# An equivariant message stage with its edge records copied to PSUM by VectorE, and its dot product reduced from PSUM

### Which function is being tuned?

```python
s1 = s @ W_up_s * MUL ** (-0.5)                      # node table: 32 scalars, 3 x 32 vector parts
v1 = jnp.einsum('nmi,mk->nki', v, W_up_v) * MUL ** (-0.5)
ss, vs, yv = s1[senders], v1[senders], edge_sh[:, 1:4]
m_v_tp = ss[:, :, None] * yv[:, None, :]
m_s_tp = jnp.einsum('emi,ei->em', vs, yv) * INV_SQRT3   # the dot over the three directions
h = jax.nn.silu(radial_embedding @ W_r1 * RADIAL_DIM ** (-0.5))
w_ss, w_vs, w_vt, w_st = jnp.split(h @ W_r2 * RADIAL_DIM ** (-0.5), 4, axis=1)
m_s = jnp.concatenate([ss * w_ss, m_s_tp * w_st], axis=1)
m_v = jnp.concatenate([vs * w_vs[:, :, None], m_v_tp * w_vt[:, :, None]], axis=1)
S = jax.ops.segment_sum(m_s, receivers, num_segments=n) * inv      # and V likewise from m_v
```

### Which lines change?

VectorE copies each group's 64 record values a slot from SBUF into PSUM; the harmonics and the receivers' places are read from there by VectorE, while ScalarE's copy for TensorE stays. The product of vectors and harmonics is written to PSUM, in one buffer in place of two. The two additions over the three directions become one reduction. The ramp of the one-hot is read from SBUF in place of PSUM, and the one-hot comes behind the finish in the order of the step, the new copy ahead of it.

```diff
--- before.py
+++ after.py
@@ -1080,11 +1080,11 @@
         species = ph.sbuf("species", [LANES, BLOCKS])
         gathered = software_dma_sems(nc, m, ph, DEEP)
         (index_ready, onehot_ready, record_ready, record_turned, turned_ready, hidden_summed, hidden_ready,
-         weights_made, products, product_ready, dot_begun, dot_ready, messages_ready, summed, first_added, added,
+         weights_made, products, product_ready, dot_ready, messages_ready, summed, first_added, added,
          cleared) = (
             ph.sem(x) for x in ("index_ready", "onehot_ready", "record_ready", "record_turned", "turned_ready",
                                 "hidden_summed", "hidden_ready", "weights_made", "products", "product_ready",
-                                "dot_begun", "dot_ready", "messages_ready", "summed", "first_added", "added",
+                                "dot_ready", "messages_ready", "summed", "first_added", "added",
                                 "cleared"))
         index = ph.sbuf("index", [SLOTS, DEEP, GROUP], I32)
         rows = ph.sbuf("rows", [SLOTS, DEEP, GROUP, D])
@@ -1093,7 +1093,6 @@
         turned = ph.sbuf("turned", [GROUP * RECORD, 2, SLOTS])
         hidden = ph.sbuf("hidden", [GROUP * RADIAL, 2, SLOTS])
         scalar_vt = ph.sbuf("scalar_vt", [SLOTS, 2, GROUP, MUL])
-        product = ph.sbuf("product", [SLOTS, 2, GROUP, 3, MUL])
         dot = ph.sbuf("dot", [SLOTS, 2, GROUP, MUL])
         message = ph.sbuf("message", [SLOTS, 2, GROUP, 2 * D])
         radial = ph.psum("radial", [128, 1, 512])
@@ -1101,8 +1100,10 @@
         weight = ph.psum("weight", [128, 2, GROUP, D])
         sums = ph.psum("sums", [128, 2, GROUP_PAIRS, 2 * D])
         skip_bank = ph.psum("skip_bank", [128, 512])
-        ramp = ph.psum("ramp", [128, 512])
-        ramp_ready = ph.sem("ramp_ready")
+        own = ph.psum("own", [128, 512])
+        product = own[:, 0:GROUP * 3 * MUL].rearrange("p (j i k) -> p j i k", j=GROUP, i=3)
+        again = own[:, GROUP * 3 * MUL:].rearrange("p (s j w) -> p s j w", s=2, j=GROUP)
+        record_again = ph.sem("record_again")
         block = ph.block()
 
         def sums_of_pair(s, p):
@@ -1200,9 +1201,7 @@
         @block.vector
         def _(dve):
             chain = Chain(dve, species_step)
-            dve.tensor_copy(ramp[:, 0:LANES], m.ramp[:, 1:1 + LANES]).then_inc(ramp_ready, 1)
-            dve.wait_ge(ramp_ready, 1)
-            for s in (onehot_ready, products, product_ready, dot_begun, dot_ready, messages_ready, first_added):
+            for s in (onehot_ready, products, product_ready, dot_ready, messages_ready, first_added, record_again):
                 dve.sem_inc(s, CREDIT)
             w_st = m.radial2[:, :].rearrange("r (j f) -> r j f", j=GROUP)[:, :, 3 * MUL:4 * MUL]
             dve.tensor_scalar(w_st, w_st, 0.5773502691896258, None, ALU.mult).then_inc(cleared, 1)
@@ -1233,7 +1232,7 @@
             def parts(k, s):
 
                 p = s % 2
-                y = record[:, s, :, 5:8].unsqueeze(3).to_broadcast([SLOTS, GROUP, 3, MUL])
+                y = again[:, p, :, 5:8].unsqueeze(3).to_broadcast([SLOTS, GROUP, 3, MUL])
                 return (rows[:, s, :, 0:MUL], rows[:, s, :, MUL:D].rearrange("p j (i k) -> p j i k", i=3), y,
                         [weight[:, p, :, MUL * n:MUL * (n + 1)] for n in range(4)],
                         message[:, p, :, 2 * MUL:].rearrange("p j (i h k) -> p j i h k", i=3, h=2))
@@ -1246,7 +1245,7 @@
 
                 dve.wait_ge(weights_made, made(k))
                 dve.nop(nofuse=True)
-                dve.tensor_tensor(product[:, p, :, :, :], vectors, y, ALU.mult).then_inc(product_ready, 1)
+                dve.tensor_tensor(product, vectors, y, ALU.mult).then_inc(product_ready, 1)
                 dve.tensor_tensor(scalar_vt[:, p, :, :], scalars, w_vt, ALU.mult)
 
                 dve.wait_ge(summed, free(k, 2))
@@ -1258,8 +1257,8 @@
                 scalars, vectors, y, (w_ss, w_vs, w_vt, w_st), halves = parts(k, s)
                 dve.wait_ge(product_ready, made(k))
                 dve.nop(nofuse=True)
-                dve.tensor_tensor(dot[:, p, :, :], product[:, p, :, 0, :], product[:, p, :, 1, :], ALU.add)\
-                    .then_inc(dot_begun, 1)
+                dve.tensor_reduce(dot[:, p, :, :], product.rearrange("p j i k -> p j k i"), AX.X, ALU.add)\
+                    .then_inc(dot_ready, 1)
                 dve.tensor_tensor(halves[:, :, :, 0, :], vectors, w_vs.unsqueeze(2).to_broadcast(
                     [SLOTS, GROUP, 3, MUL]), ALU.mult)
 
@@ -1267,10 +1266,8 @@
                 p = s % 2
                 scalars, vectors, y, (w_ss, w_vs, w_vt, w_st), halves = parts(k, s)
 
-                dve.wait_ge(dot_begun, made(k))
+                dve.wait_ge(dot_ready, made(k))
                 dve.nop(nofuse=True)
-                dve.tensor_tensor(dot[:, p, :, :], dot[:, p, :, :], product[:, p, :, 2, :], ALU.add)\
-                    .then_inc(dot_ready, 1)
                 dve.tensor_tensor(halves[:, :, :, 1, :], scalar_vt[:, p, :, :].unsqueeze(2).to_broadcast(
                     [SLOTS, GROUP, 3, MUL]), y, ALU.mult).then_inc(products, 1)
 
@@ -1280,11 +1277,23 @@
                 dve.tensor_tensor(message[:, s % 2, :, MUL:2 * MUL], dot[:, s % 2, :, :],
                                   weight[:, s % 2, :, 3 * MUL:4 * MUL], ALU.mult).then_inc(messages_ready, 1)
 
+            def copy_record_again(k, s, used):
+                dve.wait_ge(products, free(k, 2))
+                dve.nop(nofuse=True)
+                dve.tensor_copy(again[:, s % 2, :, :], m.record[:, ds(k * GROUP, GROUP), :]).then_inc(record_again, 1)
+
+            def match(k, s, used):
+                dve.wait_ge(summed, free(k, DEEP))
+                dve.nop(nofuse=True)
+                dve.wait_ge(record_again, made(k))
+                dve.nop(nofuse=True)
+                one_hots(dve, m.ramp[:, 1:1 + LANES], onehot[:, s], again[:, s % 2, :, 1:2]).then_inc(onehot_ready, 1)
+
             read_first, read_second, add = add_stages(dve, m, m.receiver_block, 2 * D, sums_of_pair, summed,
                                                       first_added, added)
             in_steps(dve, GROUPS, [
                 (3, multiply), (5, read_first), (3, begin_dot), (5, read_second), (3, end_dot),
-                (2, match_stage(dve, ramp, onehot, receiver_places(m), onehot_ready, summed, DEEP)), (3, finish), (5, add),
+                (2, copy_record_again), (3, finish), (2, match), (5, add),
                 (1, select_skip)], DEEP)
```

### Where does the old version spend its time?

The page is one execution under the profiler, slowest core; times in us unless marked ns, Lnnn a source line. Parts: engine busy times, 40 slices in busy tenths (PEclk is TensorE's granted clock), DMA queues, the critical chain, the costliest instruction groups (busy, mean ns, idle before and its releaser), DMA issues. The chain is left out here.

```text
span 7832.7 us, 155559 instructions
## 1 busy us (share of the span) xinstructions
PE 5384.8 (69%) x27545; PEld 4284.5 (55%) x27546; DVE 5471.2 (70%) x17465; ACT 2231.8 (28%) x9077; POOL 5516.2 (70%) x5788
## 2 busy tenths in 40 slices
PE   0199804444478888866666488888688887677786
PEld 0044403333344444555555478788577777577775
DVE  9999922222278888766666677777677787677776
ACT  0188700000021111122222233333333333333333
POOL 4777767777757777557777477777477776577774
PEclk9999955555578888889999777777678787687777
DMA  1000021111111111133333222222122222122221
GB/s 74 6 7 7 7 69 53 53 53 52 52 42 51 51 51 51 42 95 105 105 105 105 70 54 53 53 53 53 43 54 54 54 54 51 47 54 54 54 54 41
DMA packets 230853, 428.88 MB, mean 55 GB/s; under 512 B 99094, under 2 KB 136307, under 8 KB 229747
## 3 DMA queue, kind: packets, MB, share of 16 engines
q0 software_dynamic: 198080, 391.01, 18.8%
q1 hardware_dynamic: 32291, 31.52, 1.3%
q10 hardware_dynamic: 144, 3.41, 0.1%
HBM read 401.07 MB, written 24.49 MB: 54 GB/s over the span
## 5 line engine op out<-in xcount | busy, mean ns | idle before, releaser
L567 POOL DMA_INDIRECT gat_rows<-gat_table,gat_index x2496 | 2355.5, 944 | 979.8 <-issue 694.9
L567 POOL DMA_INDIRECT attention_rows<-attention_table,attention_index x832 | 786.2, 945 | 346.6 <-issue 251.8
L567 POOL DMA_INDIRECT equivariant_rows<-equivariant_table,equivariant_index x832 | 809.5, 973 | 309.9 <-issue 249.9
L567 POOL DMA_INDIRECT gin_rows<-in_x,gin_index x832 | 793.4, 954 | 275.4 <-issue 252.9
L629 PE MATMUL gat_sums<-gat_rows,gat_weighted 128*125 128x129 f32 x4992 | 971.8, 357 | 21.1 <-DVE gat_weighted L2110 10.8
L374 POOL DMA_INDIRECT edges_by_receiver<-record,index x781 | 762.1, 976 | 313.7 <-issue 236.9
L629 PEld LDWEIGHTS gat_sums<-gat_rows,gat_weighted 128*125 128x125 f32 x4992 | 874.2, 261 | 90.9 <-DVE gat_weighted L2110 87.5
L1991 PE MATMUL gat_turned_bank<-ident,gat_other 128*125 128x128 f32 x2496 | 545.5, 352 | 541.6 <-DVE gat_other L2039 540.5
L629 PE MATMUL gin_sums<-gin_rows,gin_onehot 128*125 128x128 f32 x1664 | 422.7, 433 | 594.5 <-DMA gin_rows<-in_x,gin_index 575.0
L2007 PEld LDWEIGHTS gat_terms_bank<-node_terms,gat_turned 125*128 125x128 f32 x4992 | 777.4, 237 | 0.0
L2007 PE MATMUL gat_terms_bank<-node_terms,gat_turned 125*128 (+1 forms) x4992 | 734.5, 269 | 0.0
(11 more groups left out here) (377 smaller groups left out, 10622.9 us busy)
## 6 DMA issues: line engine op xcount, KB each, us to landing
gat_rows<-gat_table,gat_index POOLq DMA_INDIRECT x2496
gin_rows<-in_x,gin_index POOLq DMA_INDIRECT x832, 2.5
equivariant_rows<-equivariant_table,equivariant_index POOLq DMA_INDIRECT x832, 2.5
attention_rows<-attention_table,attention_index POOLq DMA_INDIRECT x832
edges_by_receiver<-record,index POOLq DMA_INDIRECT x782, 2.1
records<-edges_by_receiver SPq DMA_DIRECT2D x1, 6656.0 KB
gat_table<-h SPq DMA_DIRECT2D x12, 380.9 KB
edges_by_receiver<-records SPq DMA_DIRECT2D x1, 3328.0 KB, 18.7
```

Of the source, the lines that this page charges most:

```text
L567: pool.indirect_dma_start(out=rows[:, j, :], out_offset=None, in_=table, in_offset=bass.IndirectOffsetOnAxis(ap=index[:, j:j + 1], axis=0))\
```

### What were the times without the change?

| | |
|---|---|
| median of 3 runs | 7844.62 us (7831.98 to 7846.37) |
| the profiled execution | 7834.1 us, span 7832.7 us |
| busy over the span: PE, VectorE, ScalarE, GpSimd | 5384.8, 5471.2, 2231.8, 5516.2 us |
| the equivariant stage's gathers | first start 2222.3 us, last 3284.1 us |
| busy in the 950 us window from 2300 to 3250 us: PE, VectorE, ScalarE, GpSimd | 828.5, 775.7, 160.6, 723.6 us |
| granted clock of TensorE in that window | 0.82 |

### Faster or slower?

New time over old: 1.0043, so close to no change.

The changed kernel takes 7878.43 us (median of 6 runs, 7856.53 to 7903.57) against 7846.22 us of the kernel before (7831.98 to 7849.28): a ratio of 1.0043, with a 95% interval of 1.0026 to 1.0061. It is slower, and its runs lie 47 us apart where those of the kernel before lie 17 us apart. The profiled execution, 7903.57 us, is the slowest of the six, so its rows show more of the loss than the median run has.

The account below looks back on a forecast made before the run. GpSimd's gathers were taken to bound the equivariant stage; shorter gathers take 25 us off, VectorE's added 41 us hides in its waiting. Forecast: 7844.6 - 24 = about 7820 us, range 7804 to 7840.

Parts of the forecast that it names:

- GpSimd's gathers set the pace of the stage: Equivariant message stage: 744 gathers in the 950 us window bound it, 1.277 us each, 974 ns busy plus about 0.30 us gap.
- VectorE operations with all operands in SBUF lengthen the gathers: Equivariant stage: all-SBUF VectorE operations hold up GpSimd; PSUM operands save 30 ns a gather, times 832, 25 us.
- VectorE's added work: Equivariant loop: reduction and copy replace two additions, 0.195 us a group, 41 us in all, hidden in 0.51 us of waiting.
- of which the prediction counted 10: Equivariant loop on VectorE: the short waits before the second addition, 10 us, go too.
- the sum: VectorE's equivariant group: 557 ns reduction plus 230 ns copy minus 592 ns of additions gives 0.195 us more.
- it isn't the limit: Equivariant message stage: PE (TensorE) was claimed not to be the limit; no size was given.
- The rival that the prediction named: Equivariant loop: strided PSUM views cost 0.6 us more a group, VectorE bounds at 5.3 us, about 7885 us; slower 0.12.

### Why was the prediction wrong?

The prediction said that GpSimd's gathers set the pace of the stage at 1.277 us each. Right: with the loop moved off the boundary VectorE in the changed kernel again waits for rows (91.9 us of a 950 us window) and for hardly anything else.

It said that VectorE operations with all operands in SBUF lengthen the gathers, and that moving them to PSUM would take 30 ns from each, 25 us in all. The inference was from few cases, and it held: in the kernel before, all 268 gathers of over 960 ns start beside one of three operations with all operands in SBUF (product, first addition, message), each lasts 0.82 us beyond that operation's end, and together they take 24 us more than at the median. In the changed kernel no gather takes over 958 ns, where the longest took 1317, and the mean went from 974 to 946 ns. With the changed kernel's VectorE loops moved by 16 instructions, and nothing else, it took 7822.65 us, 0.35% less than the kernel before, where 7820 was forecast. The Trainium skill, "SBUF — State Buffer", section "SBUF: two separate sides", describes such a mechanism: while VectorE runs in a two-port mode, GpSimd is kept from writing its descriptors. The trace agrees in the operations beside which the gathers are late; that these run in such a mode, no run here shows.

It said that VectorE's added work, 0.195 us a group, fits into its 0.51 us of waiting. The work did fit: the moved variant still waited 91.9 us for rows in the window, against 95.6 before. Even the sign was off: without its waits for rows VectorE's turn of eight groups takes 39.9 - 3.9 = 36.0 us against 40.9 - 4.1 = 36.8. The operations grew much as forecast (one reduction of 557 ns and a copy of 221 ns for two additions of 296 ns), but the waits between dependent operations shrank by more. Before the first addition VectorE had stood idle 9.3 us of the window and before the second 22.1, of which the prediction counted 10; before the reduction it is 6.3 us. The first addition in the kernel before:

```profile
L1261 DVE TENSOR_TENSOR equivariant_dot<-equivariant_product 128x128 f32<-128x128 f32 x186 | 55.0, 296 | 9.3 <-issue 5.5
```

The step that failed is that the sum counted only operations and waits. It left out what the change does to VectorE's instruction stream. The change adds 17 instructions to the loop of eight groups (267 to 284) and 12 ahead of it (1156 to 1168), mostly waits on semaphores. The loop then reached over two boundaries of the instruction blocks, at the 1175th and the 1431st instruction, where it had reached over one (the first boundary shows in the trace as a second gap at that instruction; the other is inferred, 256 on). **That is the main cause of the loss:** at each of 24 turns VectorE stands idle for 4.8 to 5.7 us, waiting for instructions, in place of 1.2 us, 116.5 us of the 950 us window. Moving the loop, with its instructions unchanged, took 56 us off the changed kernel (7878.43 to 7822.65), more than the whole loss of 32 us (in ratios to the kernel before, 1.0043 to 0.9965). With the same 16 instructions behind this loop, so that only the later loops moved, the stall stayed and the kernel took 7868.61 us, 46 us more. Moving the unchanged loop of the kernel before onto the boundary brought the same stall, 123.9 us in the window, at the same instruction. The Trainium skill, "Runtime: NRT & Kernel Launch", section "Instruction fetch mechanics", states the rule, and the trace agrees in the place of both gaps; their length, 2.98 and 1.17 us, is measured.

The stall alone should cost little, as VectorE had 3.9 us of waiting a turn to give: an estimate from these numbers is 36.0 + 4.1 = 40.1 us a turn against 39.9, 5 us over 24 turns. The second part is TensorE, of which the prediction said that it isn't the limit; that step failed too. It idles 5.4 us while VectorE stands still; in the long turns its granted clock then is 0.50, the 1.2 GHz level, for about 20 us, of which it is busy for some 17, and it gives its sums late. VectorE waited 44.9 us of the window for them, in turns of 44.4 us at a mean clock of 0.77, where turns at 0.90 took 39.9. With 14 matmuls put into the idle time, 3.3 us of it, the stall stayed, the waits fell to 14.4 us and the kernel took the time of the kernel before (ratio 1.0001); with the same 14 elsewhere it was 0.73% slower.

Three things stay open. In a short turn the clock was full again 8 us behind the stall, in a long one only after 21 us, and no run says what decides it. The long turns come more in some executions than in others with the same code of the stage (43.3 and 41.7 us a turn in two profiles), which fits the 47 us over which the changed kernel's runs lie. And the kernel before with its loop moved onto the boundary was no slower than with the loop moved past it (7859.88 and 7860.36 us), at 41.2 and 41.3 us a turn: in the one execution profiled, the fastest of ten, only three turns of 25 took over 43 us, and no run says why. Both were 10 us slower than the unmoved kernel, and 7 of these 10 us come another way: in both the gathers lose 31 us beside VectorE's all-SBUF operations, in place of 24.

The rival that the prediction named, PSUM views costing VectorE 0.6 us a group more, did not come about: in the changed kernel the product takes 555 ns (557 before), the reduction 552, the copy 219.

The sign was there to be read. The kernel before has loops of 346 instructions in its three last message stages, and two of them already stalled 2.78 and 2.79 us behind the branch. Its waits of VectorE from 4500 to 7700 us:

```profile
DVE gat_source L2048 <- DMA gat_rows<-gat_table,gat_index: 313.5, 318, 3.6
DVE gat_source L2048 <- issue: 193.1, 49, 4.3
```

The 49 idle stretches without a releaser, 193.1 us, are about one in each turn of these two loops. By its start at the 3091st instruction the second of the three loops stalled; the change moved it to the 3123rd, and there the gap is 0.23 us with the same 346 instructions. It gained no time (40.58 and 40.57 us a turn). The sign told that a stall could come, not where: counted on by 256 from the 1175th, this loop (3091st to 3436th) would cross one boundary only, at the 3223rd. In the third of these loops the second gap came at the 3880th instruction both in the changed kernel, eight instructions in, and in the kernel before moved by 30, ten in; that is a fixed place of the program again, but no multiple of 256 from the 1175th. What shifts the boundaries between the stages stays open.

### What carries over to other kernels?

Count a change's instructions, waits included, for each engine that runs a loop, and see how far the loop shifts: a loop of 267 or 284 instructions stalled 4 us more a turn or not by a shift of 14 or 16. The count of the built program alone doesn't give the boundaries, so look for the gaps in the trace. An idle stretch for "issue" that comes once in each turn of a loop is the mark of it, and instructions put ahead of the loop are a cheap test and a cheap cure; they move every later loop too (with 16 of them ahead, the first of the three loops of 346 stalled 2.72 us and the third, which had stalled, no longer did). Where an engine with slack stands still, see also what idles behind it: here the loss of 0.43% went to 0.01% when TensorE had work in the pause, though VectorE's stall stayed. And keep operations with all operands in SBUF from running beside GpSimd's gathers, or look at how many gathers start beside them before and after a change.

### What did the runs show of the hardware that was not expected?

- Between two turns of its loop VectorE stands 1.2 to 1.3 us when the loop crosses one block boundary and 4.8 to 5.7 us when it crosses two (where the second lies is inferred); the second gap came at the same instruction of the program (the 1175th) in loops that began at the 1168th and at the 1170th.
- After TensorE idled 5.4 us, its granted clock was 0.50 for some 20 us of the long turns, with TensorE busy for some 17 of them; 14 matmuls of 128x128 in the pause raised the mean in the window from 0.79 to 0.89, and the same 14 elsewhere to 0.82 with a loss of time.
- VectorE's operations with a PSUM operand left GpSimd's gathers at 944 ns in the mean and 957 at most, with VectorE busy 808 us of 950. In the kernel before 268 gathers took over 960 ns, up to 1317; every one started beside an operation with all operands in SBUF and ended 0.81 to 0.83 us behind the end of that operation.
